# One block for the last delta part and the local layers, with constants loaded in two parts

## The edit

The last delta block (t = 2) and the local layers are put into one block, opened once by whichever comes first (`keep_open`, `LastBlock`). The meeting of all engines between them is gone, and one meeting at the end clears all the semaphores. The first keys and queries of the local stage are projected inside the last delta block, in place of filler matmuls, into banks 0 and 1; the second half's output of that block moves to banks 4 and 5. The opening matmul of the score bank moves there too. The load of the second layer's weights waits for the first `rotate`, VectorE waits for the tables on a semaphore (`local_set`), and `centre` of the first tile takes over the wait for the cleared edges. At the start of the kernel the constants `msk` (7 matrices of 128x128) are reordered and loaded in two parts: the identity and the mean matrix first, the other five in a transfer of their own behind.

```diff
-M_ID, M_LE, M_GT, M_MEAN, M_ONES, M_HEADS, M_CENTRE = range(7)
+M_ID, M_MEAN, M_LE, M_GT, M_ONES, M_HEADS, M_CENTRE = range(7)
+M_FIRST = 2
...
+        def project_first(pe, kind):
+            w_first, _, _ = first_loads(room)
+            at = (W_K, W_Q)[kind]
+            pe.wait_ge(local_set, EDGE_OF_Y)
+            pe.wait_ge(w_init, 16 * W_LOADS)
+            pe.matmul(p[kind], y[:, 1:1 + P], w_first[:, at:at + 512], start=True, stop=True).then_inc(proj_done, 1)
+
+        def open_scores(pe):
+            keep_busy(pe, p[4], msk).then_inc(scores_opened, 1)
...
+@contextmanager
+def keep_open(last):
+    yield last.open()
...
-                return (p[6], p[7]) if e == 0 else (p[0], p[1])
+                return (p[6], p[7]) if e == 0 else (p[4], p[5])
...
-            with nc.Block(no_gpsimd_drain=True) as block:
+            with nc.Block(no_gpsimd_drain=True) if t < ST else keep_open(last) as block:
...
-                            sp.dma_start(msk[:], masks).then_inc(masks_loaded, 16)
-                            loads = ((rows[:], rows1.partition_broadcast(P)), (cw[:], conv), (w[:], w1), (wo[:], wo1),
+                            sp.dma_start(msk[:, 0:M_FIRST, :], masks[:, 0:M_FIRST, :]).then_inc(masks_loaded, 16)
+                            loads = ((msk[:, M_FIRST:, :], masks[:, M_FIRST:, :]), (rows[:], rows1.partition_broadcast(P)), (cw[:], conv), (w[:], w1), (wo[:], wo1),
...
                             mean_1(1)
-                            occupy(p[2], SECOND)
+                            project_first(pe, 0)
                             variance_1(1)
-                            for _ in range(2):
-                                occupy(p[2])
+                            project_first(pe, 1)
+                            open_scores(pe)
...
-                            a.wait_ge(load_done, 5 * 16)
+                            a.wait_ge(load_done, 6 * 16)
...
-            nc.all_engine_barrier(sems_to_clear=range(first_sem, x1_ready.num + 1))
+            if t < ST:
+                nc.all_engine_barrier(sems_to_clear=range(first_sem, x1_ready.num + 1))
...
-        with nc.Block(no_gpsimd_drain=True) as block:
+        with keep_open(last) as block:
...
+                    if s == 0:
+                        sp.wait_ge(rotated, 1)
...
                 def project(s, kind):
                     t, h, n = s // 2, s % 2, 3 * s + kind
+                    if n < EARLY:
+                        return
...
-                keep_busy(pe, sc, msk).then_inc(scores_opened, 1)
...
+                v.wait_ge(local_set, TABLES_SET)
                 v.memset(y1[HI, 1:2], 0.0).then_inc(init_ready, 1)
```

More of the change, by code:

```diff
@@ L1 @@
-from contextlib import ExitStack
+from contextlib import ExitStack, contextmanager
 import numpy as np
@@ L55 @@
 W_LOADS = 4
+EDGE_OF_Y, TABLES_SET = 3, 5
+EARLY = 2
 WS_AT, PACE = 2, 3
@@ L175, in build @@
         w_init, local_set = names("w_init", "local_set")
+        proj_done, scores_opened = names("proj_done", "scores_opened")
         def prefetch(sp, queries_used, count):
@@ L200, in before_local @@
                                   over_batches(w_first[:, W_S:W_1], MT), ALU.mult))
-        delta_layer(nc, sbuf, names, p, y, msk, ident, ones, cst, c,
-                    (C_EPS, C_L2, C_QSC, C_ZERO, C_NORM, C_NSC), room, pre_v2, at_kx, tt_tabs,
-                    prefetch, before_local, x, w1, conv, wo1, rows1, norm_col, masks, x1, scratch)
-        local_layers(nc, sbuf, names, p, banks, y, msk, ident, c,
-                     (C_EPS, C_ZERO, C_NORM, C_NSC), rot, weights, room, v2, kx, tabs, kmask, x1, out)
+        def project_first(pe, kind):
[4 more added lines that the diff above has]
+            pe.matmul(p[kind], y[:, 1:1 + P], w_first[:, at:at + 512], start=True, stop=True).then_inc(proj_done, 1)
@@ new lines, in open_scores @@
+        def open_scores(pe):
+            keep_busy(pe, p[4], msk).then_inc(scores_opened, 1)
+        until = whole.enter_context(ExitStack())
+        last = LastBlock(nc, until)
+        first_sem = delta_layer(nc, sbuf, names, p, y, msk, ident, ones, cst, c,
+                    (C_EPS, C_L2, C_QSC, C_ZERO, C_NORM, C_NSC), room, pre_v2, at_kx, tt_tabs,
+                    prefetch, before_local, project_first, open_scores, last, x, w1, conv, wo1, rows1, norm_col, masks, x1, scratch)
+        last_sem = local_layers(nc, sbuf, names, p, banks, y, msk, ident, c,
+                     (C_EPS, C_ZERO, C_NORM, C_NSC), rot, weights, room, v2, kx, tabs, kmask, x1, out,
+                     local_set, proj_done, scores_opened, first_sem, last)
@@ L209, in delta_layer, with __init__, open @@
+        until.close()
+        nc.all_engine_barrier(sems_to_clear=range(w_init.num, last_sem + 1))
+@contextmanager
+def keep_open(last):
+    yield last.open()
+class LastBlock:
+    def __init__(self, nc, until):
+        self.nc, self.until, self.block = nc, until, None
+    def open(self):
+        if self.block is None:
+            self.block = self.until.enter_context(self.nc.Block(no_gpsimd_drain=True))
+        return self.block
 def delta_layer(nc, sbuf, names, p, y, msk, ident, ones, cst, c, cols, room_a, room, at_tc, tt_room,
-                prefetch, before_local, x, w1, conv, wo1, rows1, norm_col, masks, x1, scratch):
+                prefetch, before_local, project_first, open_scores, last, x, w1, conv, wo1, rows1, norm_col, masks, x1, scratch):
@@ L1477, in _ @@
                     v.wait_ge(xn_ready, 1)
-            nc.all_engine_barrier(sems_to_clear=range(first_sem, x1_ready.num + 1))
+            if t < ST:
+                nc.all_engine_barrier(sems_to_clear=range(first_sem, x1_ready.num + 1))
+    return first_sem
 def first_loads(room):
@@ L1490, with local_layers @@
 EDGES_SET, ONES_SET = 1, 2
-def local_layers(nc, sbuf, names, p, banks, y, msk, ident, c, cols, rot, weights, room, v2, kx, tabs, kmask, x1, out):
+def local_layers(nc, sbuf, names, p, banks, y, msk, ident, c, cols, rot, weights, room, v2, kx, tabs, kmask, x1, out,
+                 local_set, proj_done, scores_opened, first_sem, last):
     C_EPS, C_ZERO, C_NORM, C_NSC = cols
@@ L1529, in local_layers @@
         result = sb("result", [P, MT, P])
-        (init_ready, w_loaded, tab_ready, proj_done, rotated, sq_done, v_taken, red_done,
-         ln_done, stat_done, add_done, rot_done, t_done, t_taken, high_taken, vd0, vd1, scores_opened, seeded, halved, scores_ready, max_done,
+        (init_ready, w_loaded, tab_ready, rotated, sq_done, v_taken, red_done,
+         ln_done, stat_done, add_done, rot_done, t_done, t_taken, high_taken, vd0, vd1, seeded, halved, scores_ready, max_done,
          sub_done, exp_done, pv_done, rc_done, att_done, o_done, res_done, xc_done,
@@ L1535, in local_layers @@
          hid_done, down_done, added_ready, total_turned, out_ready, out_stored, y_done) = names(
-            "init_ready", "w2_loaded", "tab2_ready", "proj_done", "rotated", "sq2_done", "v_taken",
+            "init_ready", "w2_loaded", "tab2_ready", "rotated", "sq2_done", "v_taken",
             "red_done", "ln2_done", "stat_done", "add_done", "rot_done", "t_done", "t_taken", "high_taken", "vd0", "vd1",
-            "scores_opened", "seeded", "halved", "scores_ready", "max_done", "sub_done", "exp_done", "pv_done", "rc_done", "att_done", "o2_done",
+            "seeded", "halved", "scores_ready", "max_done", "sub_done", "exp_done", "pv_done", "rc_done", "att_done", "o2_done",
             "res_done", "xc_done", "sq1_ready", "var_done", "lnv_done", "rstd2_ready", "xm_done", "xn2_ready", "gate_done",
@@ L1636, in project @@
                     t, h, n = s // 2, s % 2, 3 * s + kind
+                    if n < EARLY:
+                        return
                     if kind == 0:
-                        if t == 0:
-                            pe.wait_ge(init_ready, EDGES_SET)
                         if t >= MT:
@@ L1733, in centre @@
                 def centre(t):
+                    if t == 0:
+                        pe.wait_ge(init_ready, EDGES_SET)
                     pe.wait_ge(res_done, 2 * t + 2)
@@ L2151, in _ @@
                 layer_out(END)
-        nc.all_engine_barrier(sems_to_clear=range(init_ready.num, y_done.num + 1))
+    return y_done.num
 def shape_constants():
```

## The computation

```python
x = x + delta(layernorm(x))     # gated delta rule, 6 heads, state S carried along the sequence
x = x + local(layernorm(x))     # 6 layers, 16 heads of 64, windows of 32 tokens

def delta(x):                   # L0_attn_ref, per token:
    S = S * exp(g)
    u = (v - k @ S) * beta
    S = S + outer(k, u)
    o = q @ S
    ...
    return o @ Wo

def local(x):                   # L0_ffn_ref
    for i in range(DEPTH):
        x = attn_layer(shift_tokens(x), Wqkv[i], q_scale[i], k_scale[i], Wo[i]) + x
        x = ffn_layer(shift_tokens(x), ln_g[i], ln_b[i], W1[i], b1[i], W2[i], b2[i]) + x
    return x

def attn_layer(x, Wqkv, qs, ksc, Wo):
    q, k, v = jnp.split(x @ Wqkv, 3, -1)
    q, k = l2norm(q) * qs, l2norm(k) * ksc
    q, k = rotate(q), rotate(k)          # rotary tables, written out in the kernel as a product with tabs
    return local_attention(q, k, v) @ Wo
```

## Baseline

| what | value |
|---|---|
| median of 3 runs | 852.5 us (850.96 to 853.05) |
| the profiled execution, its own time | 855.0 us |
| its span on the slowest core | 853.2 us |
| spans of the 8 cores | 845.5 to 853.2 us |
| mean granted TensorE clock by core | 0.924 to 0.934 |
| PE busy | 771.0 us, 90% |
| DVE busy | 661.1 us, 77% |
| ACT busy | 549.0 us, 64% |
| POOL busy | 484.1 us, 57% |

### Its profile

One profiled execution on the slowest core, in us unless ns is written; L12 is line 12 of the kernel. 1 busy time (PEld: TensorE's weight loads), 2 busy tenths in 40 slices (PEclk: granted clock), 3 DMA queues, 4 the chain that ended last, 5 costly groups with the idle time before them and its releaser, 6 DMA issues. The chain is left out here.

```text
span 853.2 us, 23742 instructions; the slowest of 8 cores (845.5 to 853.2 us)
## 1 busy us (share of the span) xinstructions
PE 771.0 (90%) x8877; PEld 573.6 (67%) x8877; DVE 661.1 (77%) x1359; ACT 549.0 (64%) x1165; POOL 484.1 (57%) x557
## 2 busy tenths in 40 slices
PE   3786599989679988999999999999999999999986
PEld 1465485556568635777777777777777777777775
DVE  1747743766863459999999999999999999999963
ACT  2556342546353246678777877788777877787764
POOL 2561502464340259867776777677776777666630
PEclk9978568678858999999999999999999999999999
DMA  4002100001100442253225322532244222222220
GB/s 100 1 1 48 30 2 1 1 0 38 30 13 12 154 154 63 66 187 71 71 58 169 91 67 61 157 102 66 62 133 126 63 65 60 69 58 71 52 52 17
DMA packets 57186, 56.38 MB, mean 66 GB/s; under 512 B 22896, under 2 KB 55408, under 8 KB 56304
## 3 DMA queue, kind: packets, MB, share of 16 engines
q1 hardware_dynamic: 57072, 54.86, 24.3%
HBM read 21.10 MB, written 1.90 MB: 27 GB/s over the span
## 5 line engine op out<-in xcount | busy, mean ns | idle before, releaser
L1955 POOL TENSOR_TENSOR turn<-turn,rs 128x512 f32<-128x512 f32 x120 | 124.2, 1047 | 85.3 <-ACT rs L1846 85.3
L1946 POOL TENSOR_TENSOR turn<-prod 128x512 f32<-128x512 f32 x120 | 153.1, 1276 | 6.7 <-DVE prod L2015 6.7
L2015 DVE TENSOR_TENSOR prod<-banks,tt_tabs 128x1024 f32<-128x1024 f32 x120 | 146.2, 1222 | 9.1 <-issue 4.4
L1651 PE MATMUL banks<-w2s,y 128*128 128x512 f32 x240 | 122.9, 593 | 0.0
L1975 POOL TENSOR_TENSOR sqh<-sq 128x256 f32<-128x256 f32 x120 | 86.6, 728 | 53.6 <-ACT sq L1822 53.6
L1669 PE MATMUL banks<-msk,turn 128*128 128x128 f32 x480 | 74.8, 278 | 5.0 <-DVE at_kx L2045 4.1
L1822 ACT ACTIVATE sq<-banks 128x512 f32<-128x512 f32 x120 | 69.9, 583 | 3.7 <-DVE prod L2015 3.6
L1709 PE MATMUL banks<-pre_v,pt 128*32 128x130 f32 x1920 | 66.4, 277 | 0.0
L1669 PEld LDWEIGHTS banks<-msk,turn 128*128 128x128 f32 x480 | 53.0, 141 | 17.4 <-issue 13.0
L1688 PE MATMUL banks<-at_kx,qt 128*32 128x128 f32 x1920 | 63.4, 272 | 0.0
L1651 PE MATMUL banks<-act_room,y 128*128 128x512 f32 x120 | 61.5, 597 | 0.6 <-ACT v_tok L1835 0.3
(11 more groups left out here) (242 smaller groups left out, 1797.6 us busy)
## 6 DMA issues: line engine op xcount, KB each, us to landing
pre_v<-v_tok SPq DMA_DIRECT2D x360, 65.0 KB, 2.1
w2s<-in_weights SPq DMA_DIRECT2D x4, 2713.5 KB, 11.7
pre_v<-v_tok SPq DMA_DIRECT2D x236, 32.5 KB, 1.9
act_room<-in_weights SPq DMA_DIRECT2D x1, 2713.5 KB, 12.6
act_room<-in_weights SPq DMA_DIRECT2D x1, 2048.0 KB, 8.0
w1s<-in_w SPq DMA_DIRECT2D x1, 966.0 KB, 8.4
lower<-pre_v SPq DMA_DIRECT2D x12, 64.0 KB, 1.8
sub_a<-lower SPq DMA_DIRECT2D x4, 192.0 KB, 2.8
```

Of the source, the lines that this page charges most:

```text
L1651: pe.matmul(a_bank(n), shifted(y, t), w[t // MT % WSLOTS][:, at:at + 512], start=True, stop=True).then_inc(proj_done, 1)
L1946: gp.tensor_tensor(turn[:, r % ROTS, :, :].rearrange(halves, s=2), prod[:, r % 2, 0, :, :].rearrange(halves, s=2), prod[:, r % 2, 1, :, :] ...
L1955: gp.tensor_tensor(turn[:, r % ROTS, :, :], turn[:, r % ROTS, :, :], along(rs[:, s % 2, kind, :], DH), ALU.mult).then_inc(rot_done, 1)
L2015: v.tensor_tensor(prod[:, r % 2, :, :, :], a_bank(n).rearrange("p (h d) -> p h d", h=HU).unsqueeze(1) .to_broadcast([P, 2, HU, DH]), tabs[ ...
```

## Measured

Run time stayed within half a per cent, down by 0.37%.

| | before | after |
|---|---|---|
| median of 9 runs each | 853.05 us | 850.66 us |
| ratio after to before, 95% interval | | 0.9963 (0.9948 to 0.9979) |
| the profiled execution, its own time | 855.0 us | 850.66 us |
| its span on the slowest core | 853.2 us | 848.9 us |
| spans of the 8 cores | 845.5 to 853.2 us | 834.4 to 848.9 us |

The ratio is worth 3.2 us of 853.05 (1.8 to 4.4). The medians are taken over all nine executions of each kernel and lie 2.4 us apart, while the ratio and its interval are estimated without those in which the cores of a die ran slower at a lower clock.

What follows compares the result with a forecast made beforehand. The prediction took two chains that every later step waits for, at the start and at the seam, to set the end: 852.5 - 2.0 - 3.0 = 847.5 us, between 845.3 and 850.3 us.

Steps and rivals of the forecast that it cites:

- The start: Kernel start: identity and mean matrix land at about 4.9 us instead of 6.92, moving the first meeting by 2.0 us.
- The seam: Between delta stage and local layers: VectorE goes on at about 306.1 us instead of 309.11, a gain of 3.0 us.
- The second layer's weights: Local stage: load arrives later relative to the work; first user came several us after landing, so nothing was counted.
- The clock: Last delta part: TensorE waits for ScalarE's first squares, clock falls; about 19 us more, 866 us; slower overall 0.04.
- The rival: Experiments' Theory B: the delta stage's clock decides the slowest core, the weights' wait is hidden; no chance given.

## Afterwards

### Why the prediction was right in its gains and wrong in what comes back

**The main cause of the outcome.** The kernel became 0.37% faster (ratio 0.9963, interval 0.9948 to 0.9979; 853.05 to 850.66 us) where 5.0 us less were forecast and 3.2 measured. The range given, 845.3 to 850.3 us, was 2.2 to 7.2 us below the 852.5 us that the forecast started from, and 3.2 us lies in it; the median of 850.66 us is 0.4 us above it, as the kernel before measured 853.05 us beside it. Both gains appeared, about 2.0 us at the start (the constants in two parts) and 3.1 us at the seam (no meeting between the delta stage and the local layers), and two things took part of them back: about 3.4 us on the two of eight cores where GpSimd now waits near 3 us for the second layer's weights, one of them the slowest, and 0.9 us at the end of every core. The gap between VectorE's last `y` and its first `rotate` fell from 3.35 to 0.25 us on all cores.

**The start: the mechanism was right, its size in part by luck.** The prediction said that the identity and the mean matrix land at about 4.9 us instead of 6.92, and that the 2.0 us pass whole through the first meeting. On the slowest cores the first transposes moved from 6.92 to 4.42 us; over the eight cores the first meeting ended 2.05 us earlier (17.66 to 15.61 us). That this is the forecast 2.0 us is in part luck: over the eight cores the first transposes start at 6.34 us before, not at the 6.92 of the core that was read, and at 4.29 us after, not at 4.9, so two errors of 0.6 us cancel. The two-part load alone took 851.15 us, 1.4 us less than its runs of the kernel before (ratio 0.9983, 0.9970 to 0.9997), with its first meetings 1.6 us earlier.

**The seam: the mechanism was right, and so was its size.** The prediction had VectorE go on at 306.1 us instead of 309.11, a gain of 3.0 us; it is 3.1. What to read at such a meeting is what ends last before it, what starts first behind it, and what that waits for: here the last `y`, the two projections, and the first `rotate`, which waits for them.

**The second layer's weights: the step that failed.** The prediction said that these weights, which are loaded while the first layer runs, "arrive later relative to the work" and counted nothing for it, because "their first user came several us after they landed". It took the landing from the profiled slowest core, 10.1 us after the issue, the second shortest of the eight. In the same trace the loads took 9.2 to 12.9 us, and GpSimd's first use, in a product for that layer's rotary tables, came 14.05 us after the issue on every core. So the margin was 4.0 us on the core that was read and 1.2 us on the worst. The changed kernel issues the load 1.25 us after the first `rotate` starts, where it was issued 2.04 us before, and the work behind that `rotate` keeps its pace, so 10.8 us are left from issue to first use. The loads then took 10.2 to 13.7 us, and GpSimd waited 0.2 to 3.0 us on six of eight cores. On the two with the longest load the time from the first `rotate` to the end was 548.3 and 548.6 us; on the other six it was 544.4 to 545.4.

That this is more than a coincidence of slow cores follows from kernels with and without the wait. The seam's part of the change alone, with the constants in one transfer as before, took 852.72 us, no gain (ratio 1.0005, 0.9987 to 1.0022). With GpSimd's table products moved one half-tile, some 7 us, later it took 850.47 us (0.9969, 0.9955 to 0.9983). The same move in the kernel before changed no core's local stage (542.7 to 544.3 us against 542.8 to 544.6), since nobody waited there. The whole change with the move took 847.14 us (0.9942, 0.9920 to 0.9964), and no core's local stage was over 545.4 us even where the load landed 14.65 us after the first `rotate`.

**The clock: a small part of the same cost.** The prediction named a fall of TensorE's clock as the strongest way to a slower kernel, 866 us, from a wait for ScalarE's first squares. That wait, 1.5 us, did not lower it: the granted clock was 1.00 in the 10 us behind the seam. The later wait for the weights did: on the slowest core TensorE's matmuls stood still for 2.9 us with the granted clock at 1.00, and from 318 to 320 us, when they had gone on, it was 0.50, the lower of its two levels, 1.2 GHz. At 321 us it was 1.00 again. Over 10 us the granted clock was 0.87 around the wait and 0.96 behind it, and two projections took 1.79 us instead of 1.02. The Trainium skill, "TensorE: Matmul & The Clock Gate", Part 1, gives the clock an idle state of 1.2 GHz and a busy one of 2.4 GHz. The trace agrees, with projection matmuls of up to 1062 ns on the two cores with the long wait beside the usual 592. The loss on these cores, about 3.4 us, is little more than the wait of 2.8 to 3.0 us. An estimate from the two is that the clock adds about half a microsecond here, far from the 19 us that the prediction put on a slice of 21.3 us at half clock.

**The end: a term that was missed.** The prediction had no entry for the end. The one meeting at the end now clears the semaphores of both stages, 157, where the last one cleared 46 and the others were cleared at the seam. From ScalarE's last copy to the end it takes 3.9 us on every core instead of 3.0. In the kernel before, made to clear all of them at its end, it took 3.6 us. So 0.6 us of the 0.9 is the clearing; where the other 0.3 us come from stays open.

**The sum.** Minus 2.05 at the start, minus 3.1 at the seam and plus 0.9 at the end give minus 4.25 us. With GpSimd's table products moved, so that nobody waits, the whole change gave 4.9 us less (3.1 to 6.8); without the move it gave 3.2 us less (1.8 to 4.4). That the move brings the kernel to 847.14 us, beside the forecast of 847.5, is in part luck, as the 0.9 us at the end are still in it. How much the wait costs the whole kernel is known only roughly: the seam-only kernels with and without it differ by 3.1 us (about 1.2 to 4.9), these two by 1.8 us with overlapping intervals. An estimate from the core spans of 39 further executions of the kernel before is 1.5 us: with 3.4 us more on two of the eight cores, averaged over every pair, the slowest core is that much slower, since in about a third of the cases it is neither of the two. It assumes that the long loads fall on any two cores alike, which no run shows.

**The rival: the clock of the delta stage decides which core is slowest, and the wait is hidden.** The delta stage's length does vary, from the first meeting to the last `y` by 274.2 to 284.3 us between the cores of one execution of the changed kernel and by 281.8 to 287.5 us in the one of before. The granted clock goes with it: from 16 to 288 us it was 0.82 on the shortest of these cores of the changed kernel and 0.79 on the longest. At 10.1 us between the cores it is wider than the spread behind the first `rotate`, 4.2 us, so it has the larger part in which core is slowest; that it also widens the intervals of these ratios is likely and not shown. It does not explain why the seam-only kernel with the wait is slower than the one without, as their code is the same up to the local stage and the ratios lie apart.

### What to carry to other kernels

When work is pulled forward, list every transfer issued behind it and compare its room from issue to first use with the longest landing over all cores, not with that of the core on the page: here 10.8 us of room stood against 10.2 to 13.7. If the transfer cannot be issued earlier because its room is still in use, move its first user back into the slack before its results are needed. And a meeting that is taken away hands its clearing to the next one: if that is the last, it lies on the path.

### What the runs showed of the hardware that was not expected

- The load of the second layer's weights, 2713.5 KB in every core and kernel, took 9.2 to 13.8 us from issue to landing. The eight cores of an execution issued it within 13 us of each other, counted from each core's own start. It was not found out which cores get the long ones.
- Clearing 157 semaphores in the last meeting instead of 46 made every core's end 0.6 us longer (3.6 us instead of 3.0 to 3.1).
- TensorE's granted clock was 1.00 during its wait of 2.9 us and 0.50 some 1 us after it had resumed.
- The cores of the changed kernel's profiled execution differ by 14.5 us in span (834.4 to 848.9 us) with the same instructions: up to 10.1 us of it in the delta stage and up to 4.2 us from the first `rotate` on, where the wait above stands. The mean granted clock over the span was 0.940 on the fastest core and 0.928 on the slowest.
